# Thirty matmuls on zeros instead of fifteen ahead of the mixing

## Chip, cores and metric

The kernel runs on one core of a Trainium2 chip. The metric is the device time of one execution in microseconds; for the kernel before the median of three runs is given.

## What is computed

`x` holds 32 batches of 32 channels by 256 numbers, `itok` one index of 1 to 198 for each batch. Each batch picks a 32 x 32 matrix and mixes its channels with it; the 1024 mixed rows are the tokens of a mixture of experts (8 routed experts, two for each token, and a shared one). Cut to what matters:

```python
w = weights[itok]                                   # (32, 32, 32)
xf = einsum('bct,bcd->bdt', x, w).reshape(1024, 256)
scores = sigmoid(xf @ gate_w.T)                     # (1024, 8)
sel = top_k(scores + expert_bias, 2)
for e in range(8):
    rin = xf * score                                # tokens that chose e
    h = silu(rin @ w1[e].T) * (rin @ w3[e].T)
    routed += h @ w2[e].T
shared = silu(xf @ sw1.T) * (xf @ sw3.T) @ sw2.T
return x + routed + shared
```

## The kernel before, in words

Everything is float32. Products that need more than TensorE's quick float32 form (float32r) gives are made of a high and a low part: `hi` is a copy in float32r, made by ScalarE, `lo` the rest, made by VectorE (for activations, L401 and L447) or GpSimd (for weights, L277 and L282), and TensorE sums hi x hi, hi x lo and lo x hi in PSUM.

The order on each engine is the order in which its block is written; semaphores tie the engines together. Nothing is planned by a scheduler.

1. **Loads.** SyncE issues the index, the first half of `x` (L216), the second half, the gate, the bias, the shared weights (L222, 384 KB), the routed weights (L224, twice 1536 KB) and the residual (L225). GpSimd gathers the 32 matrices by index into `cond_rows` (L257) when the index is there.
2. **Block diagonal.** VectorE zeroes `warm` (L382), then `cond_diag` (L383) and `gate_split`, waits for the gather, turns the blocks (L386) and copies them onto the diagonal of `cond_diag`, eight tiles of 128 x 128, four batches each (L390, L392); ScalarE makes three of the eight copies (L326, L328). `diag_ready[g]` counts four copies for each half g of the tokens.
3. **Zero matmuls.** As soon as `warm` is zero, TensorE runs `WARM_UP` matmuls of 128 x 512 bfloat16 zeros into `a_ps[0]` (L530). Nobody reads what they write: the first up pass of the shared expert, much later, starts that bank afresh.
4. **Mixing (L538).** For the halves g of the tokens and the halves m of the 256 columns, four plain float32 matmuls of 128 x 128 each: `x_in` stationary, `cond_diag` moving, out to `out_ps[m][g]`, so that the result is the transpose of the mixed x. Each such matmul shows as two records in the trace, so the 16 of the program are 32 there. The last of each four raises `mixed_ready`.
5. **High and low parts of mixed x.** ScalarE's queue comes to them (`xt_hi`, L339) only after the high parts of the shared weights (L305 and L308, which wait for `shared_loaded`). VectorE makes each `xt_lo` (L401) when its `xt_hi` is there. There are four of each, in the order g, m.
6. **Gate (L548).** Four passes for g = 0, three for g = 1; then the first up pass of the shared expert (L576), the last gate pass (`last_gate_pass`, which needs the fourth `xt_lo`), four more up passes, and the turning of the logits (L610), for which ScalarE must have copied them out of PSUM (`logit_t`, L342).
7. **Routing.** VectorE and ScalarE pick two experts for each token (L418 to L442) beside the up passes of the shared expert; TensorE counts tokens and turns the chosen scores (L620, L625); VectorE copies them out (L462), SyncE writes them to memory (L227) and reads them back spread over all partitions (`scale`, L233).
8. **Experts.** For the experts in use, in pairs: up passes (L576), times the scores (L496, L500), Silu (L313), product (L503), high and low part, down passes (L599). `out_ps` also takes the residual (L486). At the end the four blocks are copied out and stored.

Of the kernel before, what the change touches and what calls it, by code (L numbers as in the profile page):

```python
# [51 lines left out]
PAIRS = EXPERTS // 2  # L52
KEY_BASE = float(2 ** 23)
HBUFS = 4
WARM_UP = 15


def adaln_ffn_kernel(nc, x, index, cond_w, bias, gate, weights, residual, scratch, out):
    with ExitStack() as ctx:
# [467 lines left out]
        def _(pe):  # L527
            pe.wait_ge(warm_zeroed, 1)
            for _ in range(WARM_UP):
                pe.matmul(a_ps[0][:], warm[:, 0:P], warm[:], start=True, stop=True)  # L530
# [166 lines left out]
```

## Time and profile before

| | |
|---|---|
| runs | 68.64, 68.27, 68.61 us; median 68.61 |
| profiled execution | span 67.5 us from first to last instruction, 875 instructions |
| busy in it | PE 58.3 us (86%), PEld 43.8, DVE 40.4, ACT 26.7, POOL 15.8 |
| granted TensorE clock, mean | 0.949 |
| chain that ended last | PE 64%, DMA 20%, DVE 6% |

No time beside its span is given for the profiled execution itself; its span of 67.5 us stands 1.1 us under the median of the runs.

The rows are read so. PE is TensorE's matmuls, PEld its weight loads, DVE VectorE, ACT ScalarE, POOL GpSimd, SPq the DMA queue of SyncE. A line of the timeline has the start in us from the first instruction, the us up to its end, the engine, the line of the kernel, the operation with what it writes and reads, and a count where records in a row are merged; in brackets stands how long the engine was idle before, and who ended it. Where a window cuts a series, the count is of the records that touch the window, and the start that of the first of them. PEclk is the granted clock as a share of 2.4 GHz, so 0.50 is 1.2 GHz. "DMA share" is the mean busy share of the core's 16 DMA engines; it can come out above 1.

### The profile page before, as it was taken

To read this page: it belongs to the slowest core of one execution; us is meant where nothing else is said; L and a number is where in the kernel's file an instruction comes from. 1 tells how busy PE (TensorE), PEld (TensorE's weight loads), DVE (VectorE), ACT (ScalarE), POOL (GpSimd) and SP (SyncE) were. 2 spreads that over 40 slices of the span, in tenths; PEclk is the share of its full clock that TensorE was granted. 3 is DMA by queue.
4 is the path that set the end of the run, shared out by engine and by line. 5 is a ranking of instruction groups with operands and counts; after the bars stand their busy time and mean duration, and the time that the engine had idled before them with its cause. 6 is when DMAs were issued, how large, how long until landed. Compare 5 with 4: busy or idle time off the path is not lost.

```text
span 67.5 us, 875 instructions
## 1 busy us (share of the span) xinstructions
PE 58.3 (86%) x246; PEld 43.8 (65%) x246; DVE 40.4 (60%) x83; ACT 26.7 (40%) x53; POOL 15.8 (23%) x29
## 2 busy tenths in 40 slices
PE   2999207999999999999959999999999999999800
PEld 1333007999868867588827688878888887888400
DVE  3400496053603979592099999986849488495520
ACT  5300025483553824700057355623753352536400
POOL 1460000191000000620009604640282008600000
PEclk9999995555999999999999999999999999999999
DMA  0576999999951000048602950000000000000393
GB/s 0 165 233 199 180 275 388 439 401 430 439 214 63 0 0 15 14 143 216 228 34 102 325 189 15 0 0 0 0 0 15 0 0 0 10 0 0 148 364 109
DMA packets 2486, 9.03 MB, mean 134 GB/s; under 512 B 592, under 2 KB 656, under 8 KB 2096
## 3 DMA queue, kind: packets, MB, share of 16 engines
q1 hardware_dynamic: 2432, 8.83, 36.7%
q0 software_dynamic: 48, 0.13, 0.8%
q8 instruction: 3, 0.05, 0.3%
q14 instruction: 3, 0.02, 0.2%
HBM read 7.88 MB, written 1.08 MB: 133 GB/s over the span
## 4 chain that ended last, share of the span: by engine, by line
PE 64%; DMA 20%; DVE 6%; issue 2%; SPq 1%; ACT 1%; ACTq 0%
PE a_ps L576 17%; PE out_ps L599 17%; PE b_ps L576 16%; PE out_ps L538 10%; DMA scale<-scratch 8%; DMA cond_rows<-cond_w,index_sb 7%; DVE cond_turned L386 3%; DMA scratch<-chosen_t 3%; DMA index_sb<-index 2%; PE a_ps L548 1%; PE b_ps L548 1%; DVE cond_diag L390 1%; DVE sa L496 1%; DVE result L524 1%; SPq L205 1%
## 5 line engine op out<-in xcount | busy, mean ns | idle before, releaser
L277 POOL TENSOR_TENSOR w_lo<-w_in,w_hi 128x256 fp32r<-128x256 f32 x12 | 9.7, 828 | 39.5 <-ACT w_hi L305 39.5
L318 ACT CAST hid_hi<-hidden 128x512 fp32r<-128x512 f32 x10 | 6.2, 623 | 10.3 <-DVE hidden L503 8.8
L538 PE MATMUL out_ps<-cond_diag,x_in 128*128 128x128 f32 x32 | 6.7, 404 | 3.4 <-DVE cond_diag L390 3.4
L313 ACT ACTIVATE silu<-sa 128x512 f32<-128x512 f32 x8 | 5.1, 634 | 11.0 <-DVE sa L496 11.0
L447 DVE TENSOR_TENSOR hid_lo<-hidden,hid_hi 128x512 fp32r<-128x512 f32 x10 | 7.9, 794 | 2.1 <-ACT hid_hi L318 2.1
L496 DVE TENSOR_TENSOR sa<-a_ps,scale 128x512 f32<-128x512 f32 x8 | 5.5, 686 | 6.1 <-PE a_ps L576 3.2
L538 PEld LDWEIGHTS out_ps<-cond_diag,x_in 128*128 128x128 f32 x32 | 6.5, 316 | 3.9 <-issue 3.9
L576 PE MATMUL a_ps<-xt_hi,w_hi 128*128 128x512 f32 x20 | 8.0, 401 | 0.9 <-ACT w_hi L305 0.8
L599 PE MATMUL out_ps<-hid_hi,w_hi 128*128 128x512 f32 x20 | 8.0, 400 | 0.0
L576 PE MATMUL b_ps<-xt_hi,w_hi 128*128 128x512 f32 x20 | 7.9, 397 | 0.0
L576 PE MATMUL b_ps<-xt_lo,w_hi 128*128 128x512 f32 x20 | 7.9, 396 | 0.0
L599 PE MATMUL out_ps<-hid_hi,w_lo 128*128 128x512 f32 x20 | 7.9, 396 | 0.0
L576 PE MATMUL a_ps<-xt_lo,w_hi 128*128 128x512 f32 x20 | 7.9, 393 | 0.0
L530 PE MATMUL a_ps<-warm 128*128 128x512 bf16 x15 | 6.0, 585 | 1.2 <-DVE warm L382 1.2
L503 DVE TENSOR_TENSOR hidden<-silu,sb 128x512 f32<-128x512 f32 x8 | 6.3, 782 | 0.8
L599 PE MATMUL out_ps<-hid_lo,w_hi 128*128 128x512 f32 x20 | 6.7, 401 | 0.0
L576 PE MATMUL a_ps<-xt_hi,w_lo 128*128 128x512 f32 x20 | 6.6, 401 | 0.0
L576 PE MATMUL b_ps<-xt_hi,w_lo 128*128 128x512 f32 x20 | 6.2, 391 | 0.0
L500 DVE TENSOR_TENSOR sb<-b_ps,scale 128x512 f32<-128x512 f32 x8 | 5.5, 684 | 0.1
L576 PEld LDWEIGHTS a_ps<-xt_hi,w_hi 128*128 128x128 f32 x20 | 3.8, 188 | 2.5 <-DVE sb L500 1.2
L401 DVE TENSOR_TENSOR xt_lo<-out_ps,xt_hi 128x512 fp32r<-128x512 f32 x4 | 2.8, 692 | 4.4 <-ACT xt_hi L339 4.4
L305 ACT CAST w_hi<-w_in 128x256 fp32r (+1 forms) x12 | 4.2, 399 | 2.5 <-DMA w_in<-weights 1.6
(80 smaller groups left out, 72.5 us busy)
## 6 DMA issues: line engine op xcount, KB each, us to landing
w_in<-weights SPq DMA_DIRECT2D x2, 1536.0 KB, 11.5
scale<-scratch SPq DMA_DIRECT2D x4, 512.0 KB, 5.0
x_in<-x SPq DMA_DIRECT2D x2, 512.0 KB, 4.5
residual_sb<-residual SPq DMA_DIRECT2D x1, 1024.0 KB, 15.0
out<-result SPq DMA_DIRECT2D x4, 256.0 KB, 2.5
w_in<-weights SPq DMA_DIRECT2D x1, 384.0 KB, 6.8
scratch<-chosen_t SPq DMA_DIRECT2D x1, 32.0 KB, 1.8
index_sb<-index SPq DMA_DIRECT2D x1, 0.1 KB, 1.6
```

Of the source, the lines that this page charges most:

```text
L277: pool.tensor_tensor(w13_lo[slot][:, part], w_in[:, source, part], w13_hi[slot][:, part].bitcast(F32), ALU.subtract).then_inc(w13_lo_ready, 1)
L305: act.copy(w13_hi[slot][:, part], w_in[:, source, part]).then_inc(w13_hi_ready, 1)
L313: act.activation(silu[k % 2][:], sa[k % 2][:], ACT.Silu).then_inc(silu_ready, 1)
L318: act.copy(hid_hi[k % HBUFS][:], hidden[k % 2][:]).then_inc(hid_hi_ready, 1)
L447: dve.tensor_tensor(hid_lo[k % HBUFS][:], hidden[k % 2][:], hid_hi[k % HBUFS][:].bitcast(F32), ALU.subtract).then_inc(hid_lo_ready, 1)
L496: dve.tensor_tensor(sa[k % 2][:], a_ps[k % 2][:], span, ALU.mult).then_inc(sa_ready, 1)
L500: dve.tensor_tensor(sbb[k % 2][:], b_ps[k % 2][:], span, ALU.mult).then_inc(sb_ready, 1)
L503: dve.tensor_tensor(hidden[k % 2][:], silu[k % 2][:], sbb[k % 2][:], ALU.mult).then_inc(hidden_ready, 1)
L530: pe.matmul(a_ps[0][:], warm[:, 0:P], warm[:], start=True, stop=True)
L538: last = pe.matmul(out_ps[m][g][:, i * P:(i + 1) * P], x_in[:, t, m * P:(m + 1) * P], cond_diag[:, t, :], start=True, stop=True)
L576: last = pe.matmul(bank[:], wv[slot][:, col:col + HID], xv[:, m, g * GT:(g + 1) * GT], start=(i == 0), stop=(i == len(passes) - 1))
L599: last = pe.matmul(out_ps[m][g][:], wv[slot][:, m * P:(m + 1) * P], hv[k % HBUFS][:], start=first and i in (0, 2), stop=final and hv is hi ...
```

## The change

TensorE runs thirty of the zero matmuls in place of fifteen. They are the same instruction each time, in the same place of its queue, ahead of the wait for `x_loaded[0]` and `diag_ready[0]`. No other engine's instructions change.

```diff
@@ -52,7 +52,7 @@
 PAIRS = EXPERTS // 2
 KEY_BASE = float(2 ** 23)
 HBUFS = 4
-WARM_UP = 15
+WARM_UP = 30
```

The loop that reads it is L528 to L530 of the TensorE block:

```python
pe.wait_ge(warm_zeroed, 1)
for _ in range(WARM_UP):
    pe.matmul(a_ps[0][:], warm[:, 0:P], warm[:], start=True, stop=True)
```

## Rows read from the trace of the kernel before

**Rows 1.** The chain that ended last, in order of time: start us, us, what

```profile
10.19 0.27 DVE cond_diag L390
...
10.60 6.68 PE out_ps L538 x32
...
28.44 5.23 DMA scale<-scratch
...
35.49 1.66 PE a_ps L576 x6
```

**Rows 2.** Busy us (xcount) of PE, PEld, DVE, ACT, POOL; PEclk, DMA share, GB/s

```profile
1.20:6.39 5.19, 5.19 (x13) 1.88 (x14) 1.18 (x2) 1.03 (x2) 1.78 (x8) 1.00 0.60 181
...
7.16:9.80 2.64, 0.00 (x0) 0.00 (x0) 2.07 (x2) 0.12 (x1) 0.00 (x0) 1.00 0.90 228
...
10.60:16.63 6.03, 6.03 (x28) 6.03 (x29) 2.02 (x6) 3.19 (x8) 2.10 (x3) 0.50 0.99 421
16.63:17.28 0.65, 0.65 (x7) 0.65 (x6) 0.57 (x1) 0.05 (x1) 0.00 (x0) 1.00 1.04 441
...
34.70:35.50 0.80, 0.02 (x2) 0.04 (x1) 0.70 (x2) 0.80 (x3) 0.00 (x0) 1.00 0.00 0
```

**Rows 3.** Timeline of PE in narrow windows, zero matmuls: start us, us, what

```profile
5.44 1.06 PE L530 MATMUL a_ps<-warm 128*128 128x512 bf16 x2
...
5.87 0.86 PE L530 MATMUL a_ps<-warm 128*128 128x512 bf16 x2
...
6.56 0.60 PE L530 MATMUL a_ps<-warm 128*128 128x512 bf16 x2
...
6.78 0.38 PE L530 MATMUL a_ps<-warm 128*128 128x512 bf16 x1
```

**Rows 4.** Timeline of PE in narrow windows, mixing; last, all records of L538

```profile
16.06 0.63 PE L538 MATMUL out_ps<-cond_diag,x_in 128*128 128x128 f32 x2
...
16.27 0.56 PE L538 MATMUL out_ps<-cond_diag,x_in 128*128 128x128 f32 x2
...
16.67 0.50 PE L538 MATMUL out_ps<-cond_diag,x_in 128*128 128x128 f32 x3
...
16.78 0.50 PE L538 MATMUL out_ps<-cond_diag,x_in 128*128 128x128 f32 x3
...
L538 PE MATMUL out_ps<-cond_diag,x_in x32: 274/421/550, 10.6 to 17.0; 128*128 128x128 f32 x32
```

**Rows 5.** Timeline of ACT, 12.5 to 21

```profile
12.78 0.71 ACT L305 CAST w_hi<-w_in 128x256 fp32r<-128x256 f32 x2 [1.59 <-DMA w_in<-weights]
...
13.70 1.27 ACT L339 CAST xt_hi<-out_ps 128x512 fp32r<-128x512 f32 x2
...
19.42 0.58 ACT L342 COPY logit_t<-b_ps 16x512 f32<-16x512 f32 x1 [0.59 <-PE b_ps L548]
```

**Rows 6.** Timeline of DVE, 12.5 to 26

```profile
14.31 1.38 DVE L401 TENSOR_TENSOR xt_lo<-out_ps,xt_hi 128x512 fp32r<-128x512 f32 x2 [2.85 <-ACT xt_hi L339]
...
17.93 0.69 DVE L401 TENSOR_TENSOR xt_lo<-out_ps,xt_hi 128x512 fp32r<-128x512 f32 x1 [0.53 <-ACT xt_hi L339]
```

**Rows 7.** Timeline of PE behind the mixing

```profile
17.04 0.48 PE L548 MATMUL a_ps<-xt_hi,gate_split 128*128 128x512 f32 x1
...
17.36 0.39 PE L548 MATMUL a_ps<-xt_lo,gate_split 128*128 128x512 f32 x1
...
18.99 0.39 PE L548 MATMUL b_ps<-xt_lo,gate_split 128*128 128x512 f32 x1
```

**Rows 8.** Landings of w_in and residual_sb; ACT taking up routed weights

```profile
L224 SPq DMA_DIRECT2D w_in<-weights x2: 432/499/566, 6.5 to 7.1; - x2
...
DMA to landing us min/median/max: 6.8/10.0/13.1
...
residual_sb<-residual SPq DMA_DIRECT2D x1, 1024.0 KB, 15.0
...
26.99 0.72 ACT L305 CAST w_hi<-w_in 128x256 fp32r x2 [0.95 <-DVE order L470]
```

## Prediction

> **What bounds the kernel now.** I read the chain of waits first. The mixing can start only when the last copy into the block diagonal is done, at 10.19 + 0.27 = 10.46 us, and then the whole mixing (L538, 32 matmul records, two for each fp32 matmul of the program) lies on the chain: 6.68 us from 10.60 [rows 1]. Later the chain goes through the trip of the scores (the scale load of 5.23 us from 28.44), and from 35.49 TensorE runs without a break to the end [rows 1]. So time taken out at the mixing is worth something only if it also reaches the routing, which feeds that load.
>
> Next the busy table by stretch, cut where the granted clock changes [rows 2]. TensorE did nothing from 7.16 to 9.80 (2.64 us, no matmul); at 9.80 the clock fell, and it stood at 0.50 (1.2 GHz) for 10.60 to 16.63, in which 28 of the 32 mixing records start or run. It came back to 1.00 (2.4 GHz) at 16.63, 6.0 us into steady mixing. The 1.00 shown for 1.20 to 6.39 is not what TensorE did: the starts of the zero matmuls are 5.87 - 5.44 = 0.43 us apart for 512 columns, which is 1.2 GHz, and 6.78 - 6.56 = 0.22 us between the last two [rows 3]; the spacing changes at about 6.4. So the zeros of today do raise the clock, 5.2 us after they began, but they end at 7.16, 3.3 us before the diagonal is ready, and what they raised is gone when the mixing needs it.
>
> **What the change does.** WARM_UP goes from 15 to 30. Nothing else moves on any engine, no wait is added, and the zeros write a PSUM bank that nobody reads before the up pass starts it afresh.
>
> The added zeros: the last of today's starts at 6.78; fifteen more at 0.22 us [rows 3] put the last start at 6.78 + 15 x 0.22 = 10.08, its slot ends at 10.30 and its record (0.38 us) at 10.46. The diagonal is ready at 10.46, so the mixing still starts at 10.60: the fifteen cost nothing, hidden under the gather, the transpose and the copies. There is no idle stretch left before the mixing but 0.3 us.
>
> The mixing: at the low clock its records start 16.27 - 16.06 = 0.21 us apart, at the high one 16.78 - 16.67 = 0.11 us [rows 4], with the DMA engines as full at that time (share 1.04) as before it (0.99) [rows 2]. So it follows the clock, and its weight loads and the transfers do not hold it at 0.21. 31 gaps of 0.11 are 3.41 us; the last record starts at 14.01 and ends, with the length of 0.28 us that the mixing has now (274 ns at the shortest, 17.0 to 17.28) [rows 1, 4], at 14.29 instead of 17.28. **The mixing is 3.0 us shorter.** The third of its four blocks ends at 10.60 + 23 x 0.11 + 0.28 = 13.41.
>
> What is late next: ScalarE. It has to turn the shared weights into their high parts before it may take the mixed blocks, and those weights land at 12.78; it comes to its first high part of x at 13.70 whatever TensorE does [rows 5]. Two of these take 1.27 us today, with no wait between them. With all four blocks ready in time they run on end: 13.70, 14.33, 14.97, 15.60, the last done at 16.2. VectorE follows with the low parts, 1.38 us for two [rows 6], so from 14.31 at 0.69 us each: 15.00, 15.69, 16.38, and the fourth ends at 17.07. Today the fourth ends at 17.93 + 0.69 = 18.62 [rows 6].
>
> The last gate pass waits for that fourth low part. Today it starts at 18.99, held by TensorE's own queue: from 17.04 it works off seven gate passes and one up pass, 1.95 us for eight [rows 7]. Now the first of them starts at about 14.3, they come as their inputs do, and TensorE waits for VectorE. The last gate pass starts at about 17.12. At the first of a run the next start comes 0.32 us on (17.04 to 17.36) [rows 7], for the other seven (1.95 - 0.32) / 7 = 0.23, so I take 0.09 off, as the last gate pass is now the first of a run: **18.99 - 17.12 - 0.09 = 1.78 us gained**. So 1.2 of the 3.0 us are lost to the queue on ScalarE and VectorE.
>
> From there on every step waits for one that is itself 1.8 us earlier: ScalarE's copy of the second logits (19.42 today [rows 5]), the turning of the logits, the routing, the write and load of the scales. The only things with a fixed hour are transfers. The routed weights are issued by 7.1 and land by about 20.2 (13.1 us at the longest); ScalarE takes them up at 26.99 today, at 25.2 then. The residual is issued right behind them and lands 15.0 us on, by some 22.7, and nothing wants it before that step either [rows 8]. Neither becomes a wait. So the whole 1.8 us should reach the end.
>
> Sum: span 67.5 - 1.8 = 65.7 us. The median of the runs, 68.61, is 1.1 us above the span of the profiled execution, which fits a fixed part around it; I subtract from the median: 68.61 - 1.8 = **66.8 us**. Bounds of the gain: from above 2.05 us, if VectorE keeps up with ScalarE (the fourth low part then ends at 16.2 + 0.69 = 16.9) and the restart costs nothing; from below 1.5 us, if the three handovers on this path (high part to low part, to gate pass, to the copy of the logits) each take 0.1 us more when engines wait for each other, which no row excludes. I take the value between them that the rows give.
>
> The Trainium skill speaks against this (TensorE: Matmul & The Clock Gate, "Part 1: The HAM clock gate (the "warmup" mystery)"): the ramp costs under 1% of a typical kernel, the number of slow matmuls differs between runs (6, 11 or 14 for one kernel), and one should not fit a kernel to a count. By it the sum would be some 67.9 us at best. The trace does not agree on the size: 6.03 us at half clock are 3.0 us, 4.5% of the span [rows 2], of which 1.8 reach the end in the sum above. On the count it has only one run.
>
> **Rivals.**
> *The clock rises later than in this profile.* With zeros at 0.43 and then 0.22 us, a rise at 9.8 instead of 6.4 leaves 20 slow ones and 10 quick ones, and the stream ends at 9.8 + 10 x 0.22 = 12.0: the mixing starts 1.4 us late. 1.1 us of that are free, since TensorE's eight passes (1.95 us) from 14.05 would be through at 16.0, ahead of the 17.12 of VectorE. It costs 0.3: 67.1 us. Even a rise at 8.0 costs nothing (16 slow, 14 quick, end 11.1). Chance 0.06.
>
> *Less is at stake in the timed runs.* If there the clock comes back in the mixing at 14.4, not 16.63, the mixing before is already 1.1 us shorter, and 1.8 - 1.1 = 0.7 us are left: 67.9 us. (The rule of the Trainium skill cited above, under 1%, comes out at the same place.) For it: the lowest run, 68.27, is 0.3 below the others. Against: the two others lie together, and 1.1 us above a span with a wholly slow mixing. Chance 0.06.
>
> *The clock falls at 9.80 all the same*, because zeros or something other than idleness decide. Then the mixing is as slow as now, and the last two or three zeros push it by 0.2 us: 68.8 us, no change. Against it: it rose on zeros at 6.4, and it stayed at 1.00 over the gap from 34.70 to 35.50, in which TensorE did 0.02 us of work [rows 2]: it fell only behind a long idle stretch. Chance 0.06.
>
> *The clock falls behind the mixing (slower).* From 14.3 to 17.1 TensorE now has only eight passes of 0.23 us, 1.9 us of work in 2.8, in waits of 0.3 to 0.5 us on VectorE. If that lets the clock fall at about 16.6, and it takes 6 us to come back as in the mixing, about 6 us of a dense stream run at half speed: 3.0 us lost against 1.8 gained, 69.8 us. It turns into a loss once more than 3.6 us of dense work are slow. Against it: the one fall seen came after 2.64 us without any matmul, and no wait here is that long. Chance 0.05.
>
> *The zeros never raise the clock or much later* (from a rise at 12.6 on nothing is left): all thirty at 0.43 end at 14.0, and the mixing starts 3.4 us late at the low clock: 72.0 us. Rows 3 show the rise in the same stream, so only 0.03.
>
> **How the numbers follow.** Forecast as worked out, 66.8 us: 0.74. The range goes from 66.3 (the gain of 2.05, and 0.3 for the spread of the runs) to 67.9: it holds the lower bound of the gain, the late rise and the smaller stake, and leaves the last three rivals out (0.14) and some tails. About 0.5% of the time, 0.34 us, can be told from no change. Faster by more than that: 0.74 + 0.06 + 0.06 = 0.86. Within it: 0.06. Slower: 0.05 + 0.03 = 0.08.
>
> **What would show it.** Right: zeros from 1.20 to about 10.4, about 13 of them slow; granted clock 1.00 right through to the end with no fall at 9.80; mixing 10.60 to 14.3 at 0.11 us a record; high parts on ScalarE on end from 13.70; last low part done at 17.1; TensorE waiting for VectorE in the gate passes; scale load issued at 26.6. Wrong: a low stretch anywhere behind 7 us, mixing records 0.21 us apart, a mixing that starts past 11.5, or a shift of 1.8 us at the gate that has shrunk by the scale load.

## The result and the profile after

The changed kernel takes 64.78 us (median of 4 runs, 64.65 to 65.36), the kernel before 68.5 us in the same series (4 runs, 68.27 to 68.64); a series is a group of runs taken together. The ratio is 0.9468, with a 95% interval of 0.9421 to 0.9516: 3.7 us less, twice the forecast 1.8, and below its range. Medians in this text are of all runs, but the ratios leave out slow runs, here those over 1.5% above the fastest of their kernel.

The profiled execution has a span of 62.9 us and a time of 64.68 us. So 1.8 us lie around the span, and 1.76 to 1.94 us do in every run whose span is on record, but for the kernel with the doubled trip below (1.5 to 1.7 us). With 1.8 us around its span of 67.5 us, the profiled execution of before took about 69.3 us, an estimate: slower than every timed run of its kernel in this series.

The granted clock in 40 slices, before:

```profile
PEclk9999995555999999999999999999999999999999
```

And after, with the busy tenths of TensorE above it:

```profile
PE   2999995999999999999999999999999999999600
...
PEclk9999999999999999999999999999999999999998
```

The row of fives is gone: once the clock is up, it holds up to the last slice. The same by stretch (PE, PEld, DVE, ACT, POOL busy, PEclk, DMA share, GB/s), as in [rows 2]:

```profile
1.20:4.42 3.22, 3.22 (x8) 1.19 (x9) 1.18 (x2) 1.03 (x2) 1.74 (x8) 1.00 0.51 168
4.42:9.43 5.01, 5.00 (x23) 2.06 (x21) 2.20 (x2) 0.22 (x1) 0.03 (x1) 1.00 0.87 272
9.43:10.13 0.70, 0.00 (x0) 0.03 (x1) 0.63 (x3) 0.65 (x3) 0.00 (x0) 1.00 0.97 404
10.13:13.94 3.81, 3.81 (x33) 3.81 (x34) 2.26 (x7) 3.12 (x8) 2.10 (x3) 1.00 1.01 426
```

Eight zeros start or run in the first 3.22 us, about 0.43 us each (the last of them shorter), so they are at 1.2 GHz, and 23 in the next 5.0 us, about 0.22 us each, at 2.4 GHz: the clock rose at 4.4, not at 6.4 as before, and the zeros end at 9.43. As in the profile before, the 1.00 in the first row is not the clock; the count is. 0.7 us later the mixing starts, and its 32 records take 3.81 us in place of 6.68 [rows 1].

ScalarE's queue, to be read against [rows 5]:

```profile
10.61 0.70 ACT L305 CAST w_hi<-w_in 128x256 fp32r<-128x256 f32 x2
11.22 0.40 ACT L308 CAST w_hi<-w_in 128x256 fp32r<-128x256 f32 x1
11.53 1.25 ACT L339 CAST xt_hi<-out_ps 128x512 fp32r<-128x512 f32 x2
13.08 0.59 ACT L339 CAST xt_hi<-out_ps 128x512 fp32r<-128x512 f32 x1 [0.31 <-PE out_ps L538]
13.98 0.59 ACT L339 CAST xt_hi<-out_ps 128x512 fp32r<-128x512 f32 x1 [0.31 <-PE out_ps L538]
...
16.08 0.58 ACT L342 COPY logit_t<-b_ps 16x512 f32<-16x512 f32 x1 [0.59 <-PE b_ps L548]
```

The shared weights are there at 10.6 or earlier, not at 12.78. ScalarE comes to x at 11.53 and then waits for TensorE, twice 0.31 us: its queue holds nothing up. And TensorE waits for nobody behind the mixing:

```profile
13.70 0.48 PE L548 MATMUL a_ps<-xt_hi,gate_split 128*128 128x512 f32 x1
14.02 0.39 PE L548 MATMUL a_ps<-xt_lo,gate_split 128*128 128x512 f32 x1
...
14.95 0.40 PE L548 MATMUL b_ps<-xt_lo,gate_split 128*128 128x512 f32 x1
```

The last gate pass starts at 15.65 (18.99 in [rows 7]), 3.3 us earlier, so all that the mixing gained is still there. The chain from the routing on:

```profile
21.82 0.11 PE out_ps L625
21.93 0.70 PE b_ps L576 x3
22.63 1.46 PE out_ps L599 x6
24.09 0.10 issue
24.19 1.63 PE a_ps L576 x6
25.82 1.39 PE b_ps L576 x6
```

The trip of the scores through memory (5.23 us of scale load in [rows 1]) is not in it: TensorE goes from the shared expert to the routed ones without waiting for it. So of the 4.6 us between the two spans 0.5 come from a mixing that starts at 10.13, not 10.60 (the last copy into the diagonal was done that much earlier), 2.9 from the mixing itself, and some 1.3 from the trip. The medians differ by 3.7 only, as the profiled execution of before was itself some 0.8 us slower than its median.

### The profile page after: what moved, and what is told of

It reads as the page before. It is cut to its first block, busy times and chain, and to the rows that moved or that the text cites. A ratio compares the mean times of both kernels' runs of the same rounds, so it can differ in the third digit from the quotient of the medians.

```text
span 62.9 us, 905 instructions
## 1 busy us (share of the span) xinstructions
PE 57.1 (91%) x261; PEld 42.3 (67%) x261; DVE 40.4 (64%) x83; ACT 26.6 (42%) x53; POOL 15.8 (25%) x29
## 4 chain that ended last, share of the span: by engine, by line
PE 78%; DMA 10%; DVE 5%; issue 1%
PE a_ps L576 23%; PE out_ps L599 22%; PE b_ps L576 22%; DMA cond_rows<-cond_w,index_sb 7%; PE out_ps L538 6%; DVE cond_turned L386 3%; DMA index_sb<-index 3%; PE a_ps L548 1%; PE b_ps L548 1%; DVE cond_diag L390 1%; DVE result L524 1%; PE out_ps L610 1%; PE out_ps L620 0%; PE out_ps L625 0%
## 5 line engine op out<-in xcount | busy, mean ns | idle before, releaser
L277 POOL TENSOR_TENSOR w_lo<-w_in,w_hi 128x256 fp32r<-128x256 f32 x12 | 9.7, 829 | 34.8 <-ACT w_hi L305 34.8
L530 PE MATMUL a_ps<-warm 128*128 128x512 bf16 x30 | 8.2, 442 | 1.2 <-DVE warm L382 1.2
L496 DVE TENSOR_TENSOR sa<-a_ps,scale 128x512 f32<-128x512 f32 x8 | 5.5, 686 | 4.8 <-PE a_ps L576 3.2
L530 PEld LDWEIGHTS a_ps<-warm 128*128 128x128 bf16 x30 | 3.3, 112 | 5.7 <-issue 2.1
L386 DVE STREAM_TRANSPOSE cond_turned<-cond_rows 32x1024 f32<-32x1024 f32 x1 | 1.9, 1947 | 4.7 <-DMA cond_rows<-cond_w,index_sb 4.7
L282 POOL TENSOR_TENSOR w_lo<-w_in,w_hi 128x256 fp32r<-128x256 f32 x5 | 4.2, 847 | 1.3 <-ACT w_hi L308 1.1
```

Of the source, the lines that this page charges most:

```text
L277: pool.tensor_tensor(w13_lo[slot][:, part], w_in[:, source, part], w13_hi[slot][:, part].bitcast(F32), ALU.subtract).then_inc(w13_lo_ready, 1)
L282: pool.tensor_tensor(w2_lo[slot][:], w_in[:, source, W13:WCOLS], w2_hi[slot][:].bitcast(F32), ALU.subtract).then_inc(w2_lo_ready, 1)
L496: dve.tensor_tensor(sa[k % 2][:], a_ps[k % 2][:], span, ALU.mult).then_inc(sa_ready, 1)
```

## Experiments

### Two profiles are two executions: fifteen and thirty zeros again

The two kernels as they are, once more, in one series. Fifteen:

> The kernel before once more, for a second profile. Theory A (what was profiled before was one execution with late transfers): the shared weights land at 10 to 11 us, not 12.8, ScalarE is not what holds the first high part of x, and the first scale load takes about 4 us instead of 5.2; span near 66.7 us with the mixing still some 6 us long at the low clock. Theory B (busy zeros, or the shift of the mixing, make the transfers quicker): the weights land at 12.8 again and the scale load takes 5.2 again. Time 68.4 to 68.6 us by both.

Thirty:

> The changed kernel once more. Both theories: 64.7 to 65.4 us, mixing 3.7 us long, no low clock behind 7 us. Theory A lets the landing of the shared weights differ between executions (10.6 to 12.8 us), with the end following only where it passes the mixing; theory B wants it at 10.6 again.

Fifteen took 67.95 us (67.59 to 68.68), thirty 65.14 (64.93 to 66.17); the kernel before, run between them, 67.34 (64.9 to 68.42). Expectation A on the landing held: ScalarE takes up the shared weights at 10.95 and 10.80. The time of fifteen was expected at 68.4 to 68.6 us and came out lower. Not foreseen was the clock. In this execution of fifteen zeros it fell while the mixing was already running:

```profile
5.97:10.47 4.50, 0.04 (x2) 0.03 (x1) 2.77 (x5) 0.87 (x3) 0.00 (x0) 1.00 0.90 315
10.47:10.88 0.41, 0.41 (x4) 0.41 (x5) 0.38 (x2) 0.39 (x2) 0.00 (x0) 1.00 1.14 480
10.88:14.29 3.41, 3.41 (x19) 3.41 (x18) 0.96 (x4) 2.08 (x6) 2.10 (x3) 0.50 0.97 414
14.29:15.91 1.62, 1.62 (x15) 1.62 (x15) 0.93 (x2) 0.77 (x2) 0.00 (x0) 1.00 1.08 463
```

TensorE had no work for 4.5 us; the mixing began at 10.47 at the high level, lost it at 10.88 and had it back at 14.29. It took 5.44 us, not 6.68. So the kernel before does not have one time. Its executions after the first series (39 of fifteen zeros, the copies among them) fall into groups by the mean clock that each lists:

| mean granted clock | executions | median us | lowest to highest |
|---|---|---|---|
| fifteen zeros, 0.947 to 0.950 | 14 | 68.2 | 67.3 to 69.4 |
| fifteen zeros, 0.960 to 0.974 | 23 | 66.8 | 65.7 to 68.1 |
| fifteen zeros, 0.996 and 0.999 | 2 | 65.1 | 64.9, 65.3 |
| thirty zeros, 0.987 to 1.000 | 14 (all series) | 65.0 | 64.7 to 66.3 |

The profile of before (0.949) belongs to the first group: the low stretch covers nearly the whole mixing. The three further profiles of fifteen zeros (0.971 and twice 0.974) belong to the second: it covers over half of it, and the mixing takes 5.4 us. The third group has no profile. By its clock it has no low stretch, and its two executions are as quick as thirty zeros. (The mean alone does not prove that: the kernel without zeros, below, lists 1.000 with a mixing that was mostly slow.) Between the first group and thirty zeros lie 68.2 - 65.0 = 3.2 us; the mixing itself differs by 2.9 in the profiles, and where the other 0.3 lie is not shown. All four runs of the kernel before in the first series were near 68.5, the first group's time (their clocks are not listed; the profiled execution had 0.949).

### How long before the mixing may the zeros end? Twenty-two

```diff
-WARM_UP = 30
+WARM_UP = 22
```

> Twenty-two zeros: they end at 7.6 to 8.6 us, 2 us or more before the mixing. Theory A1 (idle time ahead of the mixing is what lets the clock fall, and 2.6 us were enough): the mixing is partly or wholly slow, 66 to 68.5 us. Theory A2 (a shorter gap than that of before is bridged): granted clock 1.00 through the mixing and the time of thirty zeros, 64.8 us.

65.9 us median of four: 64.52 and 65.22 at a mean clock of 1.000, 66.64 and 66.58 at 0.974. By these times and clocks both theories held, each in half of the runs. The profiled one is of the slower sort:

```profile
7.90:10.44 2.54, 0.00 (x1) 0.03 (x1) 2.41 (x5) 0.87 (x3) 0.00 (x0) 1.00 0.99 398
10.44:11.53 1.09, 1.09 (x10) 1.09 (x11) 0.64 (x4) 0.55 (x2) 0.00 (x0) 1.00 1.03 423
11.53:14.94 3.41, 3.41 (x19) 3.41 (x18) 1.38 (x2) 2.08 (x5) 2.10 (x3) 0.50 1.01 432
```

2.5 us without a matmul, then 1.1 us of mixing at the high level, and only then the fall. So with this many zeros it differs from one execution to the next whether the clock is kept; the idle stretch of the two quick ones is not on record.

### Is a late mixing free? Forty

```diff
-WARM_UP = 30
+WARM_UP = 40
```

> Forty zeros: they end at 11.5 us where the clock rises at 4.4 and at 12.5 where it rises at 6.4, so the mixing starts 1.4 to 2.4 us late at the high clock. The prediction's theory (1.1 us of delay is free, since ScalarE and VectorE are what the gate waits for): 65.1 to 66.1 us. The other (TensorE is on the path from the mixing on, no delay is free): 66.2 to 67.2 us.

66.68 us (66.47 to 67.03), against 65.14 for thirty on the same chip: 1.5 us more. In the profile the clock rose at 6.7, and the zeros run up to 12.73. The chain counts the mixing from there:

```profile
1.20 11.53 PE a_ps L530 x40
12.73 3.57 PE out_ps L538 x32
```

By the timeline its first record starts at 12.57, as records overlap by their tails. That is 2.25 us later than in the second profile of thirty (10.32); the mixing ends 2.2 us later (16.30 against 14.13), and the span is 65.2 in place of 63.0, 2.2 us more. (The profiled run is the slowest of its four, that of thirty the quickest, so the medians are only 1.5 us apart.) Nothing of the delay was free, let alone 1.1 us: the theory of the prediction is refuted for weights that land as they do here (taken up at 10.75), and TensorE is on the path from the mixing on. On ScalarE every high part of x waits for the mixing here (0.31 us each, the first 1.90).

### What were the first fifteen worth? None, and ten late ones

```diff
-WARM_UP = 30
+WARM_UP = 0
```

> No zeros at all. Theory A (the zeros are worth what the clock is in the mixing, and those of before had mostly lost it by then): the mixing starts at 10.3 to 10.6 at the low clock and gets the high one only late in it or behind it, so 67 to 69 us, about what fifteen zeros give. Theory C (fifteen zeros did most of the work, and thirty a little more): 70 us or more.

66.72 us (66.02 to 68.19), beside 66.86 (65.3 to 67.91, seven runs) for the kernel before in the same series. So these runs show no gain from the fifteen zeros of before. The mixing ran 20 records in the first 4.26 us (0.21 us each, the low level, whatever the column says) and the rest at 0.11:

```profile
10.24:14.50 4.26, 4.26 (x20) 4.26 (x21) 1.33 (x5) 2.62 (x7) 2.10 (x3) 1.00 0.97 406
14.50:16.08 1.58, 1.58 (x15) 1.58 (x15) 0.93 (x2) 0.70 (x2) 0.00 (x0) 1.00 1.06 451
```

Ten zeros behind a wait for the first half of x:

```diff
-WARM_UP = 30
+WARM_UP = 10
+            pe.wait_ge(x_loaded[0], 16)
             for _ in range(WARM_UP):
```

> Ten zeros only, but behind the wait for the first half of x (about 5.5 us), so that they reach to the start of the mixing at the low clock. Theory A (what counts is that TensorE works right up to the mixing, not how many zeros it ran): the clock rises before or early in the mixing, at 9 to 12.5 us, and 65 to 66.5 us. Theory C (the number of zeros counts): no better than fifteen, 67.5 us or more.

65.23 us (64.68 to 66.97): in three runs of four ten zeros near the mixing give what thirty do, where fifteen early ones give nothing. So it is not the number that counts; but a late start leaves less time for the clock to rise. In the profile it rose at 7.7, sooner than expected, after seven slow zeros, and held over the 1.73 us up to the mixing; another run took 66.97. A later experiment shows one way in which that can come about.

This profile also shows what a landing within the usual spread can cost. The weights came at 11.88, and ScalarE then made all four high parts without a pause:

```profile
11.88 0.71 ACT L305 CAST w_hi<-w_in 128x256 fp32r<-128x256 f32 x2 [0.95 <-DMA w_in<-weights]
...
12.80 2.04 ACT L339 CAST xt_hi<-out_ps 128x512 fp32r<-128x512 f32 x4
```

The last gate pass starts 2.23 us after the first here (13.93 to 16.16), against 1.95 in the profile of after (13.70 to 15.65): 0.3 us are lost to ScalarE's queue and to VectorE behind it.

### ScalarE's queue: late weights

The residual (1 MB) is issued ahead of the shared weights, so that these land late:

```diff
+            sp.dma_start(residual_sb[:], residual).then_inc(residual_loaded, 16)
             sp.dma_start(w_in[:, 0, :], weights[:, 0, :]).then_inc(shared_loaded, 16)
...
-            sp.dma_start(residual_sb[:], residual).then_inc(residual_loaded, 16)
```

> Thirty zeros, and the residual (1 MB) is issued ahead of the shared weights, which then land at about 12.5 to 13.5 us as in the profile of before. The prediction's theory (ScalarE's high parts of x, queued behind those weights, are then what the gate waits for): the high parts start at 13.5 to 14.3, and it costs 1.2 us or more against thirty zeros, 66.0 to 66.6 us. The other (that queue has slack in any case): 64.7 to 65.3 us.

> Late weights once more. If the clock falls behind the mixing (the rival of the prediction that ends slower), there is a low stretch that begins between 13 and 18 us, in or behind the wait of TensorE for the high parts of x; if it falls ahead of it, the low stretch begins at 8 to 12 us and the mixing records are 0.21 us apart. A run without a low stretch: span 64.8 us.

> A third profile with late weights: a low stretch that begins between 13 and 18 us if the clock falls in the wait behind the mixing, at 8 to 12 us if it falls ahead of it.

Here is what the prediction saw coming for the change, and at a higher price than expected. The four runs of the first took 66.59 to 71.11 us (median 69.22), the two others 69.93 and 68.31. In the profile of the first:

```profile
13.06 0.71 ACT L305 CAST w_hi<-w_in 128x256 fp32r<-128x256 f32 x2 [3.12 <-DMA w_in<-weights]
```

TensorE is through with the mixing at 13.18 and waits 1.52 us for the first high part of x. In order of landing, ScalarE takes up the weights at 13.06 (first), 14.80 (third) and 15.62 (second), the high parts of x begin 0.92 us later, TensorE waits 1.52, 2.37 and 2.90 us for them, and the spans are 64.8, 66.4 and 68.1. The profiles with 13.06 and 14.80 have no low stretch; that with 15.62 shows the rival that the prediction gave 0.05:

```profile
10.56:14.35 3.79, 3.79 (x33) 3.61 (x32) 0.64 (x4) 0.54 (x2) 0.00 (x0) 1.00 1.01 422
14.35:17.26 2.91, 0.01 (x1) 0.03 (x1) 0.11 (x1) 1.64 (x5) 1.15 (x2) 1.00 1.03 438
17.30:20.71 3.41, 3.41 (x8) 2.42 (x9) 2.34 (x4) 1.85 (x4) 0.90 (x2) 0.50 0.71 303
```

The mixing runs at 0.11 us a record, TensorE waits 2.9 us for the first high part of x, and when it starts again the clock falls: eight passes in 3.41 us, 0.43 us each instead of 0.23. From 66.4 to 68.1 that is 1.7 us, of which 0.8 are the weights' later landing. The three runs of the first without a profile list mean clocks of 0.939 to 0.975, so they have low stretches too; where these lie is not on record. So the rival is real. It was seen behind a wait of 2.9 us and not behind 2.4 or 1.5, and the changed kernel has no such wait.

The same late weights, but the high parts of x first:

```diff
-            act.wait_ge(shared_loaded, 16)
-            w13_high(0, 0)
-            w2_high(0, 0)
             for g in range(GROUPS):
                 for m in range(KT):
                     act.wait_ge(mixed_ready, g * KT + m + 1)
                     act.copy(xt_hi[:, m, g * GT:(g + 1) * GT], ...)
+            act.wait_ge(shared_loaded, 16)
+            w13_high(0, 0)
+            w2_high(0, 0)
```

> The same late weights, but ScalarE makes the four high parts of x before those of the shared weights. If its queue was the cause in the run with late weights, the gate passes come at the pace of the mixing again, and 64.8 to 65.4 us; if TensorE's first up pass, which needs the weights too, was the cause, it stays at 66 us or more.

65.24 us (64.48 to 65.52), though the weights landed at 15.57 in its profile, nearly as late as the latest above: the queue on ScalarE was the cause. The gate passes keep TensorE at work meanwhile, and it waits only 0.6 us for the weights' high parts.

### Does that queue cost anything with the usual loads?

> The changed kernel again, as the measure for the others of this call: 64.6 to 65.4 us, all of its runs at a mean clock of 0.985 or more, against runs of the kernel before that fall into groups by their clock: about 68 us at 0.949, 66.8 us at 0.972, 65.0 us at 0.997.

> Thirty zeros, loads in their usual order, ScalarE takes the high parts of x before those of the shared weights. Theory Q (with weights landing at 10.6 to 11.5 us ScalarE's queue costs nothing): the same as thirty zeros, within 0.2 us. Rival (it costs a part in most runs): 0.3 to 0.6 us faster. A loss of up to 0.3 us is possible if the first up pass now waits for the weights' high parts.

65.07 us (64.88 to 66.28) for thirty zeros and 65.19 (64.96 to 65.29) for thirty with the high parts of x first, each in six runs: no difference, as theory Q had it. It is an insurance, not a gain. The ratios to the kernel before of this series (median 66.97 us) are 0.9755 (0.9709 to 0.9801) and 0.9773 (0.9734 to 0.9811): a smaller gain than in the first series. Of the 18 executions of the kernel before here, 13 have a mean clock of 0.96 to 0.974, that of the shorter low stretch, and 5 one of 0.947 to 0.95.

> Ten zeros behind the wait for x, and the high parts of x first. If both edits only take out what is random (late rise of the clock, late weights), the same median as thirty zeros, 64.7 to 65.3 us, with a smaller spread; if the late zeros let the clock fall in some runs, 66 us or more in those.

66.46 us (64.77 to 67.78, eight runs): worse than thirty, and not steadier. As putting x first makes no difference to thirty zeros, these eight runs also stand against the four of ten late zeros above: of the twelve only six took less than 66 us. The second expectation is the one that held, though by another way than it names. The profiled run:

```profile
5.15:9.57 4.42, 4.42 (x10) 1.29 (x10) 2.17 (x2) 0.21 (x1) 0.00 (x0) 1.00 0.88 272
9.57:10.28 0.71, 0.01 (x2) 0.03 (x1) 0.63 (x3) 0.66 (x3) 0.00 (x0) 1.00 1.14 472
10.28:14.08 3.80, 3.80 (x18) 3.80 (x19) 1.33 (x5) 1.15 (x4) 0.00 (x0) 1.00 1.00 420
14.08:15.90 1.82, 1.82 (x17) 1.82 (x17) 0.93 (x2) 1.16 (x2) 0.00 (x0) 1.00 1.01 432
```

Ten zeros in 4.42 us and 18 mixing records in 3.80 us: the clock had never risen until 14.08, in spite of 4.4 us of zeros. In the run with ten late zeros above it rose 2.8 us after the first. Zeros that start early are not waste: in all nine profiles of kernels with thirty the clock was up when the mixing began, and it took 3.8 us.

### The trip of the scores

```diff
             sp.wait_ge(scale_written, 16)
+            sp.dma_start(scratch, chosen_t[:]).then_inc(scale_written, 16)
+            sp.wait_ge(scale_written, 32)
```

> Thirty zeros, and the scores are written to memory twice, one after the other, so that the trip from the copy of the chosen scores to the first product with them takes about 9 us instead of 7.1. Theory T (the trip has some 0.3 us of slack, and a longer one costs its whole excess, as in the profile of before with its 8.4 us): PE waits about 1.6 us for the high parts of the weights, and 66.2 to 66.7 us. Rival (the trip has slack enough for 2 us): 64.7 to 65.2 us.

66.73 us (66.02 to 67.51, ten runs), 1.7 us above thirty zeros in the same series (65.07). The write is doubled (1.85 and 1.77 us in the chain), and the trip, from the copy of the chosen scores (L462 of the kernel before) to the first product with them (L496), takes 8.94 us. TensorE then waits for a high part of the weights, as it did in the profile of before (there 0.8 us):

```profile
PE a_ps L578 <- ACT w_hi L307: 1.3, 1, 1.3
```

> Fifteen zeros once more. If the long trip of the scores (8.2 to 8.4 us) was chance, it is 6.6 to 7.3 us here and TensorE runs without a wait behind it, so that the span is 66.0 us with a low stretch of 6.8 us and 64.9 with one of 3.4; if it belongs to this kernel, it is over 8 us again.

> A fourth profile of fifteen zeros: a trip of the scores of 6.6 to 7.3 us if the long one was chance, over 8 us if it belongs to this kernel.

Their trips are 7.18 and 7.65 us, their spans 65.7 and 65.0: a trip of over 8 us is not a fixed trait of the kernel before. But the two longest trips of unchanged loads are both of fifteen zeros, and four profiles are few: that the number of zeros has no part in it is not shown. Set side by side (starts from the timelines of VectorE, spans from the pages):

| profile | mixing starts, us | mixing, us | trip, us | from the copy to the end, us | span, us |
|---|---|---|---|---|---|
| before (15 zeros) | 10.60 | 6.68 | 8.39 | 42.2 | 67.5 |
| 15, again | 10.47 | 5.44 | 8.16 | 42.0 | 65.9 |
| 15, third | 11.29 | 5.38 | 7.18 | 41.0 | 65.7 |
| 15, fourth | 10.12 | 5.44 | 7.65 | 41.4 | 65.0 |
| none | 10.24 | 5.84 | 7.28 | 41.0 | 65.1 |
| after (30 zeros) | 10.13 | 3.81 | 7.09 | 40.9 | 62.9 |
| 30, again | 10.32 | 3.81 | 6.61 | 40.9 | 63.0 |
| 40 | 12.57 | 3.73 | 7.16 | 40.9 | 65.2 |
| 30, trip doubled | 10.11 | 3.81 | 8.94 | 43.0 | 64.9 |

Up to the copy the time is that of the mixing's end and a fixed piece (8.0 us in each of these profiles); behind it, it is 40.9 to 41.0 us up to a trip of about 7.3 and grows beyond it by about as much as the trip, or a little more: 7.65 gives 0.5 us more than 40.9, 8.16 gives 1.1, 8.39 gives 1.3 and 8.94 gives 2.1.

## Why the prediction was wrong

*What the fifteen zeros do, and why the mixing is slow:* right for the profile it was read from: the clock rises on zeros, is lost over the idle stretch, and the mixing follows it. In two of the three later profiles of fifteen zeros it is lost only in the mixing behind that stretch, and it comes back sooner.

*The added zeros cost nothing:* right, 9.43 against a mixing that starts at 10.13. (That start was put at 10.60; it too differs between executions, 10.1 to 11.3 with fifteen zeros.) When the clock rises late they come closer: a third profile of thirty zeros has them run to 10.46, and the mixing starts at 10.39, among their tails.

*The mixing is 3.0 us shorter:* right, 2.87 in the profiles. The sum had 3.69 us for it and it took 3.81: the first two records start 0.18 us apart (10.13 and 10.31), the others 0.112 in the mean, not 0.11.

**The step that failed is "What is late next: ScalarE", "it comes to its first high part of x at 13.70 whatever TensorE does".** The 12.78 us at which the shared weights landed was taken as an hour of the kernel; it was that of one execution. In eleven other profiles with the usual loads and the usual order on ScalarE it takes up the weights at 10.6 to 11.9, and at 12.78 only there. At 10.6 the queue is through before the second block is mixed. The experiments with late weights show that the mechanism was rightly seen (taken up at 13.06, when the mixing is through at 13.2, and ScalarE is what the gate waits for), and that this kernel meets it only when its weights are late: at 11.88 it cost 0.3 us, at 10.6 nothing. With it falls the sum: of the 1.2 us that it took as lost at ScalarE and VectorE nothing was lost, TensorE does not wait for VectorE in the gate passes, and the 1.1 us of delay that the first rival counted as free are not there (forty zeros: 2.25 us later, 2.2 us longer). With this step put right the sum would have been 68.6 - 3.0 = 65.6 us, still 0.8 above the 64.78 measured; the next two points are on that rest.

*Everything behind shifts by the same amount:* right as far as it went, 3.34 us at TensorE from the end of the mixing to the last gate pass. But the profile before had a trip of 8.39 us, 1.3 us beyond what TensorE covers. The prediction let this trip shift as it was. It varies between executions (6.61 to 8.39 us without the doubled write), and it was 7.09 in the profile of after.

*"1.1 us above the span ... fits a fixed part around it":* wrong. The part around is 1.8 us, so the profiled execution was 0.8 us slower than the median. Of its two odd waits only the long trip cost it time; the late landing was hidden behind the slow mixing, as TensorE goes from the mixing to the gate without a break: the first gate pass starts at 17.04 [rows 7], and the mixing ends at 17.28. A profile that is slower than the timed runs can show waits that these don't have.

*The rivals:* "less at stake in the timed runs" is true for the kernel before as such. After the first series more than half of its executions have the mean clock of the shorter low stretch, and the gain then is 66.8 - 65.0 = 1.8 us. That this is the forecast number is chance: no ScalarE queue is behind it. In the first series, by their times, they had the long one, and the gain was 3.7. Of these, 3.2 are the distance of the first group from thirty zeros in the table of the clock; the remaining 0.5 are within the spread between series, and nothing here takes them apart. What sets how soon the clock falls and comes back in an execution stays open.

The Trainium skill (TensorE: Matmul & The Clock Gate, "Part 1: The HAM clock gate (the "warmup" mystery)") says that the number of slow matmuls differs from run to run. The traces agree: 13 slow or partly slow zeros in the profile before, 8 after, 13 with forty. By another sentence of the Trainium skill there, that the ramp (the slow time until the clock is up) costs under 1% of a typical kernel, the change would have been worth 0.7 us at most, an estimate; the runs show 1.8 to 3.2 us, since the clock was not only slow to rise but was lost again where the path needed it.

## What to carry to other kernels

Warm-up work is worth what is left of it when the real work starts. Here it had to begin early, so that the clock was up, and to end close to the real matmuls: thirty zeros that ended at most 0.9 us ahead of them kept the clock in every profile, twenty-two lost it in some executions, and fifteen that ended 3.4 us or more ahead showed no gain over none. Ten that began late did well in half of their runs. Before a wait of a profile (a landing at 12.78, a trip of 8.4 us) is put into a sum, compare the span of that execution with the timed runs and, if there are several profiles, see which of its hours come back. And where an engine's queue has a wait for a transfer ahead of work that may be ready, try the ready work first: here it cost nothing measurable with the usual loads (65.07 and 65.19 us), and with late weights it took the median from 69.2 to 65.2 us.

## What the runs showed of the hardware

How long TensorE had no matmul does not alone say when the clock falls. In two of the profiles it fell in the idle stretch: before the change 2.6 us after the last zero (at 9.80), and in the third profile of fifteen zeros after 5.0 us (at 11.19, 0.1 us ahead of the mixing). In three others, with 2.5, 3.9 and 4.5 us without a matmul, it did not fall there but 1.1, 1.3 and 0.4 us into the mixing that followed (twenty-two zeros at 11.53, the fourth profile of fifteen at 11.4, the second at 10.88), so TensorE was slowed down while it was fully at work. It held over 1.5 and 2.4 us without a matmul (the first and third profile with late weights) and over 1.7 us (ten late zeros), and fell behind 2.9 us, as the gate passes began.

The rise varies as well: it came 2.8 us after the first zero in one execution (ten late zeros), 3.2 in another (after), 5.5 in a third (forty), and in one (ten late zeros with x first) not within 4.4 us of zeros and 3.8 us of mixing with 0.7 us between them.
